# Attention rows 5 and 6: the scan's result split in two by VectorE, and Wo multiplied in three rounded products

## The chip, the cores and the metric

The kernel runs on one core of one Trainium2 chip. The metric is the device time of an execution in microseconds. Before the change the median of three runs is 167.8 us (166.95 to 169.74).

## What is computed

The input `x` has 8 rows of 512 steps with 128 features. A block of three residual parts is applied: a recurrent gated feed-forward part ("FFN"), an attention part in the RWKV manner, and the same FFN again.

```python
x = x + 0.5 * ffn(layernorm(x))
x = x + attn(layernorm(x))
x = x + 0.5 * ffn(layernorm(x))

# ffn: a scan over the 8 rows, each a matrix of 512 x 128
f = sigmoid(xt @ wf.T + c @ uf.T + bf);  i = sigmoid(xt @ wi.T + c @ ui.T + bi)
g = tanh(xt @ wc.T + c @ uc.T + bc);     c = f * c + i * g
h = tanh(x @ wo.T + c_final @ uo.T + bo)

# attn: for each row, over its 512 steps
xk, xv, xr = (xn * tm + prev * (1 - tm)) for tmk, tmv, tmr
k = xk @ Wk.T;  v = xv @ Wv.T;  r = sigmoid(xr @ Wr.T)
S = decay * S + k * v            # a scan over the 512 steps
out = x + r * (S @ Wo.T)
```

## The kernel before

The 8 rows stand in SBUF as `X`. Work on a row is done either row-wise (steps on the partitions, for the layer norms) or transposed (128 features on the partitions, 512 steps in the free dimension, for products and scans). TensorE changes between the two by four transposes against an identity (`transpose4`, L895).

Nearly every product is made in three rounded products. An operand is split into a high part in the rounded 32-bit type (float32r) and a low part, the difference; `product3` (L889) then multiplies high by high (L891), low weight by high data (L892) and high weight by low data (L893) into one PSUM bank. The product with Wo in the attention is the exception: one matmul in full float32 (L1125), which the profile records as two instructions.

There are two passes. The first, from the start to about 47 us, runs the scan of the first FFN over the rows (`slot0` of every engine). In it GpSimd also prepares weights in its spare time (`mix_part`, L448): the mixed attention weights for t = 2 to 4, their high part at t = 5, their low part at t = 7. The second, from about 55 us, has nine slots (`slot1(t)` of every engine, t = 0 to 8). Slot t does the attention of row t and the second FFN's gates of row t - 1 (`tp`), and the first steps of rows further on. After it, from about 153 us, come the outputs of the second FFN.

Every engine has its own program with a fixed order, and they are tied by semaphores alone; so the order of the work on an engine is the order of the lines. In slot t = 5 or 6:

- TensorE: the k, v and r products of row t (18 matmuls), the c products of the gates of row t - 1 (`gates_c`, 9 matmuls), the Wo product into `ps_o` (L1125), the transposes of `y_rows` (L1141, signals `t2`), the transposes of `z_rows` for row t + 1, the transposes of `ro` (`attention_rows`, L1075, signals `t3`), and the x products of the gates (L1162, L1163, L1165).
- VectorE: the new FFN state `c`, its high part `c_hi` (L785) and low part `c_lo` (L789), `kv` (L810), the scan into `s_sb` (L813), the statistics of row t + 2 if there is one (`stats1`, L561 and L565; in slot 5 for row 7, in slot 6 none), `ro` = `ps_o` times `r_sb` (L827), `x_lo` (L832), `a_lo` (L717), `X` (L841), its statistics (L569, L574), and `fc` (L662).
- ScalarE: `y_rows` (L175), `r_sb` (L283), `x_hi` (L318), `a` and `a_hi` (L250, L251), the three gates (L327), `z_rows`, `k_sb` (L297).
- GpSimd: the scalars of a layer norm (L364 to L378), `res` (L494), the scalars for row t + 2 and t + 1 (`sc1_main`, `residual_scalars`, L364 to L388), and `ig` = gate 0 times gate 1 (L547), which `c` of the next slot waits for.

The wait that the Wo product has is for the scan:

```python
wait(pe, "scan", t + 1)
wait(pe, "x2", t)
t_e.matmul(ps_o[:], w_t[:, 11], s_sb[:], start=True, stop=True).then_inc(s("o_mm"), 1)
```

Of the kernel before, what the change touches and what calls it, by code (L numbers as in the profile page):

```python
# [27 lines left out]
F32 = mybir.dt.float32  # L28
F32R = mybir.dt.float32r
ALU = mybir.AluOpType  # L30
ACT = mybir.ActivationFunctionType

P = 128
T = 8
N = 512
# [3 lines left out]

WARM = 2  # L40
Y0_POOL = 1
NEGATED = [0]
ADDED = [2, 4, 6]
ADD_AT = {0: [2, 4], 2: [6]}
# [6 lines left out]
def macaron_kernel(nc, x, out, weights, vectors):  # L51
    ctx = ExitStack()
    with ctx:
        def sb(name, shape, dt=F32):
            return ctx.enter_context(nc.sbuf_tensor(name, shape, dt))

        def sem(name):
            return ctx.enter_context(nc.semaphore(name))
# [4 lines left out]
        w_t = sb("w_t", [P, len(WEIGHTS), P])  # L63
# [23 lines left out]
        a = sb("a", [P, N])  # L87
        a_hi, a_lo = sb("a_hi", [P, 2, N + 2], F32R), sb("a_lo", [P, 2, N + 2], F32R)
        k_sb, kv, s_sb = sb("k_sb", [P, N]), sb("kv", [P, N]), sb("s_sb", [P, N])
        r_sb, ro = sb("r_sb", [P, N]), sb("ro", [P, N])  # L90


# [8 lines left out]
        ps_k, ps_v, ps_r, ps_o = bank[1], bank[2], bank[3], bank[4]  # L101
# [9 lines left out]
        def s(name):  # L111
            if name not in S:
                S[name] = sem(name)
            return S[name]
# [10 lines left out]
        def wait(eng, name, value):  # L125

            if value <= 0:
                return
            eng.wait_ge(s(name), value)
# [11 lines left out]
        def flat(tile):  # L141
            return tile.rearrange("p n d -> p (n d)")
# [24 lines left out]
        def _(act):  # L167
# [48 lines left out]
            def slot0(t, par):  # L216
                first = t == 0
                for hf in range(2):
# [9 lines left out]
                    if hf == 1:  # L228
                        y0(t + 2, par, range(NT - Y0_POOL))
                    elif not first:  # L230
# [115 lines left out]
        def _(pool):  # L346
            g_e = nc.gpsimd
# [6 lines left out]
            def scalars(ln, t, par, own, done, used, tiles=slice(0, NT)):  # L354
# [9 lines left out]
                g_e.tensor_scalar(q[0], var, by, plus, ALU.mult, ALU.add).then_inc(s(own), 1)  # L364
                by_dve = ln == 2 and t in NEGATED
                count = 3 * t - (sum(n < t for n in NEGATED) if ln == 2 else 0)
                if by_dve:
# [5 lines left out]
                if by_dve:  # L373
                    wait(pool, own, count + 2)
                    wait(pool, "mean2_neg", NEGATED.index(t) + 1)
                else:
# [61 lines left out]
            def y0_rest(t, par):  # L438
# [3 lines left out]
                wait(pool, "t0", t - 1)  # L442
                for n in range(NT - Y0_POOL, NT):
                    i = g_e.tensor_scalar(y_rows[:, par, n], X[:, t, n], sc[:, 0, par, 1, n:n + 1],
# [3 lines left out]
            def mix_part(t):  # L448


                if t == 2:
                    pool.wait_ge(s("w2_loaded"), 16)
                    pool.wait_ge(s("tm_ready"), 1)
                if t in (2, 3, 4):
                    j = t - 2
                    for prev in range(2):
                        i = g_e.tensor_scalar(mix[:, 2 * j + prev], w_t[:, 8 + j],
                                              tm_rest[:, j:j + 1] if prev else V[("tmk", "tmv", "tmr")[j]], 0.0,
                                              ALU.mult, ALU.add)
                    if j == 2:  # L460
                        i.then_inc(s("mix_ready"), 1)
                if t == 5:
                    g_e.tensor_scalar(flat(mix_hi[:]), flat(mix[:]), 1.0, 0.0, ALU.mult,
                                      ALU.add).then_inc(s("mix_hi"), 1)
                if t == T - 1:
                    pool.wait_ge(s("mix_hi"), 1)
                    g_e.tensor_tensor(flat(mix_lo[:]), flat(mix[:]), flat(mix_hi[:]).bitcast(F32),
                                      ALU.subtract).then_inc(s("mix_lo"), 1)
# [85 lines left out]
        def _(dve):  # L554
            v_e = nc.vector
# [237 lines left out]
            def slot1(t, par):  # L793


                tp, qpar = t - 1, 1 - par
                now = t < T
                nxt = t + 1 < T
                nxt2 = t + 2 < T
                before = t >= 1  # L800
                before2 = t >= 2
                if before2:
                    c_new(t - 2)
                    c_high(t - 2)
                    c_rest(t - 2)

                if now:
                    wait(dve, "k", t + 1)
                    wait(dve, "v_mm", t + 1)
                    v_e.tensor_tensor(kv[:], ps_v[:], k_sb[:], ALU.mult).then_inc(s("kv"), 1)  # L810
                    wait(dve, "kv", t + 1)
                    wait(dve, "o_mm", t)
                    v_e.tensor_tensor_scan(s_sb[:], decay[:, 0:1].to_broadcast([P, N]), kv[:], 0.0,  # L813
                                           ALU.mult, ALU.add).then_inc(s("scan"), 1)
                if t == 0:
                    low_a(1, 1)
                elif t == 1:
                    dve.wait_ge(s("sc2"), 1)
                    normalise_rest(y_rows[:, 0], X[:, 0], 2, 0).then_inc(s("y2_rest"), 1)
                    front1(3, 1)  # L820
                elif nxt2:
                    stats1(t + 2, par)
                if now:
                    wait(dve, "o_mm", t + 1)
                    wait(dve, "r", t + 1)
                    wait(dve, "t3", t)
                    v_e.tensor_tensor(ro[:], ps_o[:], r_sb[:], ALU.mult).then_inc(s("ro"), 1)  # L827
                if t == 1:
                    stats1(3, 1)
                if before:  # L830
                    wait(dve, "x2_hi", tp + 1)
                    v_e.tensor_tensor(x_lo[:, tp], ps_t[:], x_hi[:, tp].bitcast(F32),  # L832
                                      ALU.subtract).then_inc(s("x2_lo"), 1)
                if before and t + 3 < T:
                    front1(t + 3, qpar)
                if nxt and before:
                    low_a(t + 1, qpar)
                if now:
                    wait(dve, "t3", t + 1)
                    wait(dve, "res1", t + 1)  # L840
                    v_e.tensor_tensor(flat(X[:, t]), ps_o[:], flat(res[:, par]), ALU.add).then_inc(s("x2"), 1)  # L841
                    wait(dve, "sc2", t - 1)
                    wait(dve, "x2", t + 1)
                    for n in range(NT):
                        bn_part(X[:, t], 2, par, n, "bn2")
                    wait(dve, "bn2", t + 1)
                    for n in range(NT):
                        aggregate_part(2, par, n, "mv2")
                    if t in NEGATED:
                        wait(dve, "mv2", t + 1)  # L850
                        v_e.tensor_scalar(sc[:, 2, par, 2], mv[:, 2, par, :, 0], -1.0, 0.0, ALU.mult,
                                          ALU.add).then_inc(s("mean2_neg"), 1)
                if before:
                    if tp == 0 or tp >= T - 2:
                        wait(dve, "gate2", GATES * tp + 2)
                        i_gate = ps_gate[0][:] if tp == T - 2 else gate[:, 0]
                        v_e.tensor_tensor(ig[:], i_gate, gate[:, 1], ALU.mult).then_inc(s("ig2"), 1)
                    wait(dve, "gate2", GATES * (tp + 1))
                    if tp == T - 2:
                        v_e.tensor_tensor(ps_gate[2][:], ps_gate[2][:], c[:], ALU.mult).then_inc(s("fc2"), 1)  # L860
                    else:
                        if tp == T - 1:
                            dve.wait_ge(s("c2_kept"), 1)
                        forget(tp, slice(0, N), fc, c).then_inc(s("fc2"), 1)

            for t in range(T + 1):
                slot1(t, t % 2)
# [18 lines left out]
        def _(pe):  # L886
            t_e = nc.tensor
# [202 lines left out]
            def slot1(t, par):  # L1090
# [23 lines left out]
                if now:  # L1114
                    if t + 4 < T:
                        wait(pe, "seed", t + 1)
                        out1_x(t + 4, False).then_inc(s("h1_mm"), 1)
                    if before:
                        wait(pe, "c2_lo", tp)
                        gates_c(tp, range(GATES))  # L1120
                    wait(pe, "scan", t + 1)
                    wait(pe, "x2", t)
                    if t == 0:
                        wait(pe, "h1", 4)
                    t_e.matmul(ps_o[:], w_t[:, 11], s_sb[:], start=True, stop=True).then_inc(s("o_mm"), 1)  # L1125
                if before:
                    if not now:
                        for n in range(4):
# [25 lines left out]
                if before:  # L1154
# [3 lines left out]
                    for g in range(GATES):  # L1158
                        if not now and g == 2:
# [6 lines left out]
                                   stop=True).then_inc(s("gate2_mm"), 1)  # L1166
# [81 lines left out]
```

## Time and profile before

| | before |
|---|---|
| median of three runs | 167.8 us (166.95 to 169.74) |
| the profiled execution | 167.67 us, of which the span is 165.9 us |
| TensorE busy | 154.5 us, 93% of the span |
| VectorE busy | 134.9 us, 81% |
| ScalarE, GpSimd busy | 110.5 us (67%), 109.4 us (66%) |
| share of TensorE in the chain that ended last | 70% |
| one slot of the second pass (104.74 to 115.92) | 11.2 us |
| the slots of rows 5 and 6, Wo product to Wo product | 10.95 and 10.94 us |

The profile's span runs from the first to the last instruction recorded; 1.77 us of the execution's time lie around it. Names: PE is TensorE, PEld its weight loads, DVE VectorE, ACT ScalarE, POOL GpSimd. L12 is line 12 of the kernel. The chain that ended last is followed back from the last instruction, at each step to what released it. A matmul's recorded end is modelled and lies past the start of the next one, so the pace of TensorE is read from start to start.

### The profile page before, as it was taken

The numbers are of one execution on the slowest core, as the hardware profiler recorded it, in microseconds if no ns is written. First come the engines' busy times: TensorE is split into PE (matmuls) and PEld (weight loads), VectorE is DVE, ScalarE is ACT, GpSimd is POOL, SyncE is SP. The second block draws the span as 40 slices with busy tenths as digits, with TensorE's granted clock in tenths as the row PEclk, the third lists the DMA queues.
The fourth block names the chain that finished last, engine by engine and source line by source line (L and its number), as shares of the span: only waits on it lengthen the run. The fifth ranks groups of instructions, "written<-read, shape, count | busy, mean of one in ns | idle before, by whom it ended". The sixth has DMA issues, their size and how long they took to land.

```text
span 165.9 us, 2928 instructions
## 1 busy us (share of the span) xinstructions
PE 154.5 (93%) x859; PEld 124.7 (75%) x859; DVE 134.9 (81%) x389; ACT 110.5 (67%) x225; POOL 109.4 (66%) x209
## 2 busy tenths in 40 slices
PE   6798899999999799999999999999999999988990
PEld 2587899999987687578788787787777775775880
DVE  2978999997987885999889799899696795856683
ACT  3648777779645694878697696796775834543660
POOL 1895778889266698858879979879889493410000
PEclk9959999999999999999999999999999999999999
DMA  5940000000000000000000000000000000000058
GB/s 181 358 158 0 6 0 2 2 4 0 0 0 6 0 0 0 0 0 4 2 0 0 2 4 2 0 0 0 0 0 4 0 0 0 4 0 0 4 205 301
DMA packets 2896, 5.18 MB, mean 31 GB/s; under 512 B 448, under 2 KB 448, under 8 KB 2880
## 3 DMA queue, kind: packets, MB, share of 16 engines
q1 hardware_dynamic: 2592, 4.72, 8.0%
q10 hardware_dynamic: 288, 0.27, 0.5%
q8 instruction: 7, 0.11, 0.3%
q14 instruction: 9, 0.07, 0.1%
HBM read 2.89 MB, written 2.10 MB: 30 GB/s over the span
## 4 chain that ended last, share of the span: by engine, by line
PE 70%; DVE 17%; POOL 4%; issue 3%; ACT 2%; DMA 2%; DVEq 0%; POOLq 0%
PE bank L891 13%; PE bank L892 13%; PE bank L893 12%; PE bank L897 8%; PE bank L1125 4%; PE bank L958 3%; PE bank L1165 3%; PE bank L1163 3%; PE bank L1162 3%; PE bank L945 2%; DVE bn L569 2%; PE bank L947 2%; DVE X L881 2%; DMA X<-x 2%; DVE c_hi L685 1%
## 5 line engine op out<-in xcount | busy, mean ns | idle before, releaser
L175 ACT ACTIVATE y_rows<-X,sc 128x128 f32<-128x128 f32 x46 | 19.3, 490 | 10.5 <-POOL sc L378 10.4
L891 PE MATMUL bank<-c_hi,wc_hi 128*128 128x256 f32 (+1 forms) x68 | 22.8, 335 | 0.2 <-DVE c_lo L689 0.2
L892 PE MATMUL bank<-c_hi,wc_lo 128*128 128x256 f32 (+1 forms) x68 | 21.7, 320 | 0.0
L893 PE MATMUL bank<-c_lo,wc_hi 128*128 128x256 f32 (+1 forms) x68 | 21.7, 319 | 0.0
L494 POOL TENSOR_SCALAR res<-x,sc 128x128 f32<-128x128 f32 x32 | 20.9, 664 | 0.2 <-POOL sc L388 0.2
L891 PE MATMUL bank<-a_hi,mix_hi 128*128 128x512 f32 (+1 forms) x52 | 20.0, 385 | 0.3 <-DVE a_lo L741 0.3
L892 PE MATMUL bank<-a_hi,mix_lo 128*128 128x512 f32 (+1 forms) x52 | 19.7, 378 | 0.0
L893 PE MATMUL bank<-a_lo,mix_hi 128*128 128x512 f32 (+1 forms) x52 | 19.6, 378 | 0.0
L224 ACT ACTIVATE gate<-bank,v_cols 128x256 f32<-128x256 f32 x42 | 16.8, 475 | 2.1 <-PE bank L893 2.1
L372 POOL TENSOR_TENSOR sc<-sc,minus_half 128x4 f32<-128x4 f32 (+1 forms) x16 | 17.2, 1073 | 1.3
L478 POOL TENSOR_TENSOR ig<-gate 128x256 f32<-128x256 f32 x16 | 11.9, 746 | 7.8 <-ACT gate L224 7.4
L327 ACT ACTIVATE gate<-bank,v_cols 128x512 f32<-128x512 f32 x19 | 13.1, 688 | 3.0 <-PE bank L1165 2.9
L891 PEld LDWEIGHTS bank<-c_hi,wc_hi 128*128 128x128 f32 x68 | 12.8, 188 | 2.3 <-DVE c_lo L789 0.8
L569 DVE BATCH_NORM_STATS2 bn<-X 128x6 f32<-128x128 f32 x60 | 13.4, 280 | 1.0 <-DVE X L841 0.5
L893 PEld LDWEIGHTS bank<-c_lo,wc_hi 128*128 128x128 f32 x68 | 12.8, 188 | 1.1
L892 PEld LDWEIGHTS bank<-c_hi,wc_lo 128*128 128x128 f32 x68 | 12.8, 188 | 0.7
L175 ACT ACTIVATE z_rows<-x,sc 128x128 f32<-128x128 f32 x29 | 12.5, 483 | 1.0 <-POOL sc L378 1.0
L945 PE MATMUL bank<-x_hi,wx_hi 128*128 128x256 f32 x48 | 12.0, 292 | 0.7 <-issue 0.7
L891 PEld LDWEIGHTS bank<-a_hi,mix_hi 128*128 128x128 f32 x52 | 9.8, 188 | 3.2 <-DVE a_lo L717 0.9
L364 POOL TENSOR_SCALAR sc<-mv 128x4 f32<-128x4 f32 (+1 forms) x16 | 5.2, 327 | 9.4 <-DVE mv L574 5.1
L893 PEld LDWEIGHTS bank<-a_lo,mix_hi 128*128 128x128 f32 x52 | 9.8, 189 | 2.0
L892 PEld LDWEIGHTS bank<-a_hi,mix_lo 128*128 128x128 f32 x52 | 9.8, 188 | 1.8
(155 smaller groups left out, 436.7 us busy)
## 6 DMA issues: line engine op xcount, KB each, us to landing
X<-x SPq DMA_DIRECT2D x8, 256.0 KB, 4.9
out<-X SPq DMA_DIRECT2D x8, 256.0 KB, 2.2
w_t<-weights SPq DMA_DIRECT2D x2, 256.0 KB, 4.9
w_t<-weights ACTq DMA_DIRECT2D x1, 256.0 KB, 3.8
v_cols<-vectors ACTq DMA_DIRECT2D x1, 5.5 KB, 2.9
```

The lines of the kernel that those rows point to most:

```text
L175: i = sc_e.activation(dst[:, n], src[:, n], ACT.Identity, scale=sc[:, ln, par, scale_at, n:n + 1], bias=sc[:, ln, par, bias_at, n:n + 1])
L224: sc_e.activation(gate[:, g, cols], ps_half[hf][g][:, :HALF], gate_fn[g], bias=bias(t, g)).then_inc(s(f"gate1_{hf}"), 1)
L327: sc_e.activation(dst, ps_gate[g][:], gate_fn[g], bias=bias(tp, g)).then_inc(s("gate2"), 1)
L372: g_e.tensor_tensor(q[1], q[0], minus_half[:, tiles], ALU.pow).then_inc(s(own), 1)
L478: g_e.tensor_tensor(ig[:, cols], gate[:, 0, cols], gate[:, 1, cols], ALU.mult).then_inc(s(f"ig1_{hf}"), 1)
L494: i = g_e.tensor_scalar(res[:, par, n], x_row[:, n], sc[:, 1, par, 5, n:n + 1], sc[:, 1, par, 6, n:n + 1], ALU.mult, ALU.add)
L569: i = v_e.bn_stats(bn[:, ln, par, n], src[:, n])
L891: t_e.matmul(dst, w_hi, r_hi, start=start, stop=False, skip_group_check=shared)
L892: t_e.matmul(dst, w_lo, r_hi, start=False, stop=False, skip_group_check=shared)
L893: return t_e.matmul(dst, w_hi, r_lo, start=False, stop=stop, skip_group_check=shared)
L897: i = t_e.transpose(dst[:, n * P:(n + 1) * P], src[:, n], ident[:])
L945: t_e.matmul(ps[g], wx_hi[:, g], x_hi[:, t, cols], start=True, stop=False)
```

## The change

For rows t = 5 and 6 (`SPLIT`) VectorE makes, behind the scan, a high part `s_hi` of `s_sb` (a copy into float32r) and a low part `s_lo` (a subtraction). TensorE multiplies in three products (`wo_hi` by `s_hi`, `wo_lo` by `s_hi`, `wo_hi` by `s_lo`) in place of the full one; the first waits for `s_hi`, the third for `s_lo`. GpSimd makes `wo_hi` and `wo_lo`, of 128 columns each, once, at t = 6 of the first pass. The other six rows keep the full product.

```diff
--- before.py
+++ after.py
@@ -39,6 +39,7 @@
 
 WARM = 2
 Y0_POOL = 1
+SPLIT = [5, 6]
 NEGATED = [0]
 ADDED = [2, 4, 6]
 ADD_AT = {0: [2, 4], 2: [6]}
@@ -87,6 +88,8 @@
         a = sb("a", [P, N])
         a_hi, a_lo = sb("a_hi", [P, 2, N + 2], F32R), sb("a_lo", [P, 2, N + 2], F32R)
         k_sb, kv, s_sb = sb("k_sb", [P, N]), sb("kv", [P, N]), sb("s_sb", [P, N])
+        wo_hi, wo_lo = sb("wo_hi", [P, P], F32R), sb("wo_lo", [P, P], F32R)
+        s_hi, s_lo = sb("s_hi", [P, N], F32R), sb("s_lo", [P, N], F32R)
         r_sb, ro = sb("r_sb", [P, N]), sb("ro", [P, N])
 
 
@@ -459,6 +462,11 @@
                                               ALU.mult, ALU.add)
                     if j == 2:
                         i.then_inc(s("mix_ready"), 1)
+                if t == 6:
+                    g_e.tensor_scalar(wo_hi[:], w_t[:, 11], 1.0, 0.0, ALU.mult, ALU.add).then_inc(s("wo_hi"), 1)
+                    pool.wait_ge(s("wo_hi"), 1)
+                    g_e.tensor_tensor(wo_lo[:], w_t[:, 11], wo_hi[:].bitcast(F32),
+                                      ALU.subtract).then_inc(s("wo_lo"), 1)
                 if t == 5:
                     g_e.tensor_scalar(flat(mix_hi[:]), flat(mix[:]), 1.0, 0.0, ALU.mult,
                                       ALU.add).then_inc(s("mix_hi"), 1)
@@ -812,6 +820,11 @@
                     wait(dve, "o_mm", t)
                     v_e.tensor_tensor_scan(s_sb[:], decay[:, 0:1].to_broadcast([P, N]), kv[:], 0.0,
                                            ALU.mult, ALU.add).then_inc(s("scan"), 1)
+                    if t in SPLIT:
+                        wait(dve, "scan", t + 1)
+                        v_e.tensor_copy(s_hi[:], s_sb[:]).then_inc(s("s_hi"), 1)
+                        wait(dve, "s_hi", SPLIT.index(t) + 1)
+                        v_e.tensor_tensor(s_lo[:], s_sb[:], s_hi[:].bitcast(F32), ALU.subtract).then_inc(s("s_lo"), 1)
                 if t == 0:
                     low_a(1, 1)
                 elif t == 1:
@@ -1122,7 +1135,15 @@
                     wait(pe, "x2", t)
                     if t == 0:
                         wait(pe, "h1", 4)
-                    t_e.matmul(ps_o[:], w_t[:, 11], s_sb[:], start=True, stop=True).then_inc(s("o_mm"), 1)
+                    if t in SPLIT:
+                        pe.wait_ge(s("wo_lo"), 1)
+                        wait(pe, "s_hi", SPLIT.index(t) + 1)
+                        t_e.matmul(ps_o[:], wo_hi[:], s_hi[:], start=True, stop=False)
+                        t_e.matmul(ps_o[:], wo_lo[:], s_hi[:], start=False, stop=False)
+                        wait(pe, "s_lo", SPLIT.index(t) + 1)
+                        t_e.matmul(ps_o[:], wo_hi[:], s_lo[:], start=False, stop=True).then_inc(s("o_mm"), 1)
+                    else:
+                        t_e.matmul(ps_o[:], w_t[:, 11], s_sb[:], start=True, stop=True).then_inc(s("o_mm"), 1)
                 if before:
                     if not now:
                         for n in range(4):
```

## Rows read from the trace of the kernel before

**Rows 1.** The profile page: span, busy time of each engine, granted TensorE clock.
```profile
span 165.9 us, 2928 instructions
...
PE 154.5 (93%) x859; PEld 124.7 (75%) x859; DVE 134.9 (81%) x389; ACT 110.5 (67%) x225; POOL 109.4 (66%) x209
...
PEclk9959999999999999999999999999999999999999
```

**Rows 2.** The page's chain that ended last: share of the span by engine.
```profile
PE 70%; DVE 17%; POOL 4%; issue 3%; ACT 2%; DMA 2%; DVEq 0%; POOLq 0%
```

**Rows 3.** The chain of waits in order of time, 100 to 142 us: start, us, what.
```profile
115.69 0.23 PE bank L893
115.92 0.86 PE bank L1125 x2
```

**Rows 4.** Timeline of VectorE, row 5: start us, us, line, tiles, [idle before <-releaser].
```profile
114.14 1.28 DVE L813 TENSOR_TENSOR_SCAN s_sb<-decay,kv 128x512 f32<-128x512 f32 x1
115.34 0.84 DVE L561 BATCH_NORM_STATS2 bn<-x 128x6 f32<-128x128 f32 x4
...
116.81 0.69 DVE L827 TENSOR_TENSOR ro<-bank,r_sb 128x512 f32<-128x512 f32 x1 [0.22 <-PE bank L1125]
117.88 0.69 DVE L832 TENSOR_TENSOR x_lo<-bank,x_hi 128x512 fp32r<-128x512 f32 x1 [0.38 <-ACT x_hi L318]
119.22 0.69 DVE L717 TENSOR_TENSOR a_lo<-a,a_hi 128x512 fp32r<-128x512 f32 x1 [0.64 <-ACT a_hi L251]
```

**Rows 5.** Timeline of TensorE around the Wo product of rows 5 and 6.
```profile
115.75 1.02 PE L1125 MATMUL bank<-s_sb,w_t 128*128 128x512 f32 x2
116.61 0.60 PE L897 MATMUL bank<-ident,y_rows 128*128 128x128 f32 x4
...
117.56 0.66 PE L897 MATMUL bank<-ident,ro 128*128 128x128 f32 x4
117.97 0.48 PE L1162 MATMUL bank<-x_hi,wx_hi 128*128 128x512 f32 x1
118.29 0.40 PE L1163 MATMUL bank<-x_hi,wx_lo 128*128 128x512 f32 x1
118.63 0.50 PE L1165 MATMUL bank<-x_lo,wx_hi 128*128 128x512 f32 x1
118.97 0.40 PE L1162 MATMUL bank<-x_hi,wx_hi 128*128 128x512 f32 x1
...
126.71 1.02 PE L1125 MATMUL bank<-s_sb,w_t 128*128 128x512 f32 x2
127.56 0.60 PE L897 MATMUL bank<-ident,y_rows 128*128 128x128 f32 x4
```

**Rows 6.** Timeline of VectorE, the second half of slot 6.
```profile
121.82 0.72 DVE L662 TENSOR_TENSOR fc<-gate,c 128x512 f32<-128x512 f32 x1
...
123.30 0.43 DVE L785 CAST c_hi<-c 128x512 fp32r<-128x512 f32 x1
123.76 0.69 DVE L789 TENSOR_TENSOR c_lo<-c,c_hi 128x512 fp32r<-128x512 f32 x1
...
125.09 1.28 DVE L813 TENSOR_TENSOR_SCAN s_sb<-decay,kv 128x512 f32<-128x512 f32 x1
```

**Rows 7.** Timeline of ScalarE: the copy that VectorE's subtraction at 117.88 waits for.
```profile
117.25 0.60 ACT L318 ACTIVATE x_hi<-bank 128x512 fp32r<-128x512 f32 x1 [1.17 <-PE bank L897]
```

**Rows 8.** Timeline of GpSimd in slot 6.
```profile
120.14 0.19 POOL L388 TENSOR_SCALAR sc<-sc 128x4 f32<-128x4 f32 x1
120.69 1.29 POOL L547 TENSOR_TENSOR ig<-gate 128x512 f32<-128x512 f32 x1 [0.37 <-issue]
122.07 0.52 POOL L364 TENSOR_SCALAR sc<-mv 128x4 f32<-128x4 f32 x1
```

**Rows 9.** Timeline of GpSimd, first pass: after row 6 of the first FFN.
```profile
45.47 0.73 POOL L478 TENSOR_TENSOR ig<-gate 128x256 f32<-128x256 f32 x1 [1.35 <-ACT gate L224]
```

**Rows 10.** One line's instructions: GpSimd's products of 128 columns, ns min/median/max.
```profile
L457 POOL TENSOR_SCALAR mix<-w_t,v_cols x3: 378/378/379, 25.3 to 35.2; 128x128 f32<-128x128 f32 x3
```

## Prediction

> **What bounds the kernel now.** I read four views, in this order. The page first: TensorE is busy 93% of the span, VectorE 81% [rows 1], and 70% of the chain that ended last is TensorE's [rows 2]. That is a mean over stages, so next the chain in order of time around rows 5 and 6: it stays on TensorE from product to product and passes through the Wo product, 0.86 us each [rows 3]. Third, the engines' timelines around that product. The reader is to see two things there. In row 5 VectorE is nearly as late as TensorE: the scan ends at 114.14 + 1.28 = 115.42, only 0.33 before the Wo product starts at 115.75, and before `ro` VectorE was idle for just 0.22 [rows 4, 5]. In row 6 the scan ends at 125.09 + 1.28 = 126.37, 0.34 before 126.71 [rows 5, 6]. Last, GpSimd's timeline, for what its added work meets.
>
> **What TensorE gives up and gains.** The full product takes 0.86 from its start to the next one's (115.75 to 116.61, 126.71 to 127.56 [rows 5]). A rounded product of 128x512 takes 0.23 in the stream [rows 3]; three take 0.70. If nothing waits, TensorE gains 0.16 a row, 0.32 in both. Each of the three loads its weights, but so do all others at that pace.
>
> A gain a little larger comes from the Trainium skill, "VectorE: DVE Perf Modes", "The TRN2 errata": it gives a matmul 6 + columns cycles, that is 518 / 2.4 GHz = 0.216 us, as an estimate 0.65 for three and 0.42 gained in both rows. The trace has 0.23; I keep the trace's.
>
> **What VectorE adds.** The copy `s_hi` has a twin, the copy of `c` into `c_hi`, SBUF to SBUF, same size and types: 0.43. The subtraction has a twin in `c_lo`: 0.69. Behind a result that it must wait for on its own engine an instruction starts 0.03 later (123.30 + 0.43 = 123.73, next at 123.76) [rows 6]. So `s_lo` ends 0.03 + 0.43 + 0.03 + 0.69 = 1.18 after the scan. TensorE sees a VectorE result after 0.06: `x_lo` ended at 117.88 + 0.69 = 118.57 and its product started at 118.63 [rows 4, 5]. After such a stop the next instruction comes 0.34 later (118.63 to 118.97), not 0.23 [rows 5]. **The transposes behind the Wo product can therefore start no sooner than 1.18 + 0.06 + 0.34 = 1.58 after the end of the scan.** That sum, not 0.70, is the new length.
>
> The same page's cycle table has 58 + elements/2 cycles for a copy and 58 + elements for a subtraction at 0.96 GHz; as an estimate 0.33 and 0.59, 0.20 less a row, and the result below would be about 0.4 us slower in place of 0.8. The twins show 0.43 and 0.69 [rows 6], and the page itself says that this formula is too low for single operations; I go by the twins.
>
> **Row 5.** The transposes start at 115.42 + 1.58 = 117.00 instead of 116.61: +0.39. The second product is no issue (`s_hi` ends at 115.88, the first two products run at about 115.94 and 116.28, done before `s_lo` at 116.60). From the transposes of `y_rows` the delay goes on to `x_hi` on ScalarE, which waited for them at 117.25 [rows 7]: +0.4 as well, then `a_hi`, which `a_lo` waited for on VectorE (idle 0.64 [rows 4]): +0.4. So VectorE's order behind `a_lo` runs 0.4 late.
> There is a second path. On VectorE the statistics of row 7 are queued behind `s_lo` and are now 1.18 late. They were done 0.22 before `ro` at 116.81 [rows 4], at 116.59; now at 117.77. `ro` waits no more for TensorE but for its place in the queue. Independent instructions overlap by 0.08 (scan end 115.42, next at 115.34 [rows 4]), so it starts at 117.69, +0.88. Its transposes followed at 117.56, 0.06 behind its end; now 118.44. Then the x products at 118.85 and 119.17; `x_lo` is back to back with `ro` (118.30 to 118.99), so its product no longer stops: 119.40, the next 119.64 instead of 118.97 [rows 5]. TensorE leaves row 5 with +0.67, VectorE with +0.4. VectorE's idle 0.22 + 0.38 + 0.64 = 1.24 [rows 4] has swallowed its 1.18.
>
> **Row 6.** TensorE would reach the Wo product at 126.71 + 0.67 = 127.38 and, unhindered, the transposes at 127.38 + 0.70 = 128.08. VectorE's scan ends at 126.37 + 0.40 = 126.77, so the transposes start at 126.77 + 1.58 = 128.35 against 127.56 [rows 5]: +0.79. This bound overrides the +0.67. No statistics stand between `s_lo` and `ro` in slot 6, so `ro` follows the product as before and everything behind it, row 7 with its full product and the outputs, is late by the same 0.79. I find no slack after it: in slot 7 TensorE is bound as before, by the same order.
>
> **GpSimd.** In the first pass it adds one product and one subtraction of 128 columns behind `ig` of row 6. It then sat idle for 1.35 before the `ig` of row 7 [rows 9]. The product: 0.38 [rows 10]. The subtraction is not in the trace: below by 0.38, above by `ig`'s 0.73 for 256 columns with two inputs [rows 9]. I take 0.5; at the worst 0.38 + 0.1 + 0.73 = 1.21 still fits. Cost 0; without that cover the row's `ig` and so the recurrence would be late by the excess.
> In slot 6 its scalars of row 7 wait for the 1.18 late statistics: L388 ends at 120.33 + 1.18 = 121.51 instead of 120.33, and `ig` runs at about 121.59 to 122.88. `c` needs it at the end of `fc`, 121.82 + 0.40 + 0.72 + 0.03 = 122.97 [rows 6, 8]. It is hidden, by 0.1 only. The four new semaphores and one more wait at the product are met long before or sit ahead of the late one; 0, at most some 0.05 each.
>
> **Sum.** 167.67 (the profiled execution; the median is 167.8) + 0.39 + 0.40 = 168.46. I say **168.5 us**, 0.8 slower; that lies within 2%, about what a measurement of this kernel can tell from no change.
>
> **Rivals.**
> *TensorE's gain counts, not slower.* If `s_lo` comes before the third product's place, 115.75 + 0.47 = 116.22, the gain stands: 167.67 - 0.32 = 167.35. For that the scan must end by 116.22 - 0.06 - 1.18 = 114.98, or the split must be 0.44 shorter in row 5. Against it: 115.42 [rows 4], and twins of the same size and types. Chance 0.12; intermediate lengths give 167.4 to 168.2.
> *VectorE becomes the bound.* If its idle time is not to be had, both rows pay all of 1.18 us: 167.67 + 2.36 = 170.0. For: in row 5 the idle 1.24 exceeds 1.18 by 0.06. Against: that idle time lies on the right side of the added work [rows 4], and row 6 has no statistics to be late. Chance 0.13.
> *GpSimd is late with `ig`.* Small GpSimd operations are longer beside some VectorE work: L364 is 0.52 at 122.07 against 0.19 for a like one at 120.14 [rows 8]. If two of those that shift are stretched by 0.33, `ig` ends 0.66 later, 0.57 past its cover; `c`, the scan and the split follow: 168.46 + 0.57 = 169.0. Chance 0.13. The Trainium skill, "GPSIMD Engine Reference", "Key points", says that GpSimd shares SBUF interfaces with VectorE and contends with its instructions that have two SBUF inputs or run in a 2-port mode; by that rule `s_hi` and `s_lo` are such work. The trace agrees as far as the 0.52 goes.
> *The clock.* TensorE's granted clock is full, 2.4 GHz, from the fourth of the page's 40 slices on [rows 1]. A slice is 165.9 / 40 = 4.15 us; one at 1.2 GHz does the work of 2.07 and so adds 2.07 (170.5), two add 4.1 (172.6). The stops added are 0.1 to 0.5 long, like the one at 118.63 [rows 5] that left the clock full. Chance 0.05.
>
> **Chances.** Forecast (168.1 to 168.8) 0.57, the rivals 0.12, 0.13, 0.13, 0.05. The range of 8 in 10 takes in the first rival's 167.35 and most of the second, and the difference between the medians of two sets of runs: 167.3 to 169.8. Faster by over 2% (under 164.4): no mechanism, 0.02. Slower by over 2% (over 171.2): the clock and what I overlooked, 0.05. Within: 0.93.
>
> **What the profile after would show.** TensorE: from the first Wo product to the transposes of `y_rows` 1.06 us in row 5 (115.94 to 117.00) and 0.97 in row 6 (127.38 to 128.35) in place of 0.86, with a stop on `s_lo` in both. VectorE: `ro` of row 5 without idle time before it; before `ro` of row 6 about 0.6 of idle time, behind `s_lo` (127.95 to 128.55). Slot 5 to 6 longer by 0.4 to 0.7, slot 6 to 7 by what is left of 0.8, all else as long as before. Wrong would be: `ig` of GpSimd as what `c` waits for (third rival); no stop on `s_lo` (first); a copy or subtraction of other lengths than 0.43 and 0.69; a changed first pass.

## The result and the profile after

The changed kernel takes 169.18 us (median of four, 168.86 to 170.76) against 167.42 for the kernel before beside it. The ratio of fast executions is 1.0129, interval 1.0082 to 1.0176; it is higher than the 1.0105 of the two medians because it leaves out a slow execution of the kernel before, 169.74. Five more rounds gave 1.014 (1.0089 to 1.019). The profiled execution took 169.4 us, span 167.6.

The page of the changed kernel, lines that answer to [rows 1, 2]:

```profile
span 167.6 us, 2940 instructions
...
PE 154.9 (92%) x861; PEld 123.7 (74%) x861; DVE 138.5 (83%) x393; ACT 110.5 (66%) x225; POOL 112.5 (67%) x211
...
PEclk9999999999999999999999999999999999999999
...
PE 52%; DVE 31%; issue 5%; ACT 3%; DMA 3%; POOL 2%; DVEq 0%; SPq 0%; POOLq 0%; ACTq 0%
```

TensorE is hardly busier, VectorE and GpSimd are busier by 3.6 and 3.1 us, and the chain that ended last has moved from TensorE (70% to 52%) to VectorE (17% to 31%). The clock is full in every slice, so it was not the clock. (In the kernel before, the third slice stood at 5 [rows 1]; that is ahead of everything compared below.)

Line numbers have moved: the products of `product3` are L904 to L906, the transposes L910, `fc` is L670, `ig` L555, `res` L502. VectorE's timeline answers to [rows 4, 6]:

```profile
114.03 1.28 DVE L821 TENSOR_TENSOR_SCAN s_sb<-decay,kv 128x512 f32<-128x512 f32 x1
115.35 0.51 DVE L825 CAST s_hi<-s_sb 128x512 fp32r<-128x512 f32 x1
115.90 0.82 DVE L827 TENSOR_TENSOR s_lo<-s_sb,s_hi 128x512 fp32r<-128x512 f32 x1
116.64 0.86 DVE L569 BATCH_NORM_STATS2 bn<-x 128x6 f32<-128x128 f32 x4
...
117.83 0.66 DVE L840 TENSOR_TENSOR ro<-bank,r_sb 128x512 f32<-128x512 f32 x1
...
122.31 1.47 DVE L670 TENSOR_TENSOR fc<-gate,c 128x512 f32<-128x512 f32 x1
123.82 0.69 DVE L787 TENSOR_TENSOR c<-fc,ig 128x512 f32<-128x512 f32 x1
...
126.33 1.28 DVE L821 TENSOR_TENSOR_SCAN s_sb<-decay,kv 128x512 f32<-128x512 f32 x1
127.65 0.51 DVE L825 CAST s_hi<-s_sb 128x512 fp32r<-128x512 f32 x1
128.19 0.82 DVE L827 TENSOR_TENSOR s_lo<-s_sb,s_hi 128x512 fp32r<-128x512 f32 x1
129.61 0.69 DVE L840 TENSOR_TENSOR ro<-bank,r_sb 128x512 f32<-128x512 f32 x1 [0.60 <-PE bank L1144]
```

The reader is to see three things. The copy takes 0.51 and the subtraction 0.82, not the 0.43 and 0.69 of their twins. `ro` of row 5 has no idle time before it. And `fc` between the Wo products of rows 5 and 6 takes 1.47 us where it took 0.72 [rows 6]. (The prediction and the expectations count it to slot 6, where its `c` is made; in VectorE's program it is the last instruction of slot 5, and `ig` too is the last of GpSimd's.) TensorE's timeline answers to [rows 5]:

```profile
116.01 0.47 PE L1141 MATMUL bank<-s_hi,wo_hi 128*128 128x512 f32 x1 [0.20 <-DVE s_hi L825]
116.32 0.40 PE L1142 MATMUL bank<-s_hi,wo_lo 128*128 128x512 f32 x1
116.77 0.50 PE L1144 MATMUL bank<-s_lo,wo_hi 128*128 128x512 f32 x1
117.11 0.60 PE L910 MATMUL bank<-ident,y_rows 128*128 128x128 f32 x4
...
118.54 0.66 PE L910 MATMUL bank<-ident,ro 128*128 128x128 f32 x4 [0.40 <-DVE ro L840]
...
119.51 0.39 PE L1186 MATMUL bank<-x_lo,wx_hi 128*128 128x512 f32 x1
119.73 0.40 PE L1183 MATMUL bank<-x_hi,wx_hi 128*128 128x512 f32 x1
...
128.30 0.47 PE L1141 MATMUL bank<-s_hi,wo_hi 128*128 128x512 f32 x1 [0.19 <-DVE s_hi L825]
128.61 0.40 PE L1142 MATMUL bank<-s_hi,wo_lo 128*128 128x512 f32 x1
129.06 0.51 PE L1144 MATMUL bank<-s_lo,wo_hi 128*128 128x512 f32 x1
129.41 0.60 PE L910 MATMUL bank<-ident,y_rows 128*128 128x128 f32 x4
```

GpSimd's answers to [rows 8]:

```profile
113.80 3.24 POOL L502 TENSOR_SCALAR res<-x,sc 128x128 f32<-128x128 f32 x4
...
118.00 0.20 POOL L367 TENSOR_SCALAR sc<-mv 128x4 f32<-128x4 f32 x1 [0.96 <-DVE mv L573]
...
119.94 0.52 POOL L386 TENSOR_SCALAR sc<-mv 128x4 f32<-128x4 f32 x1
...
121.79 0.19 POOL L391 TENSOR_SCALAR sc<-sc 128x4 f32<-128x4 f32 x1
121.94 1.29 POOL L555 TENSOR_TENSOR ig<-gate 128x512 f32<-128x512 f32 x1
```

The scalars of row 7 wait 0.96 for the statistics (L573), `ig` starts at 121.94 instead of 120.69, and `fc` on VectorE ends at 123.78, 0.55 after `ig`. Two pieces of the chain in order of time show that the long `fc` and the `c` behind it are what the end waited for:

```profile
122.39 1.40 DVE fc L670
...
123.82 0.70 DVE c L787
```

**A stretch to compare by.** Executions differ by up to 2 us before the second pass already: the Wo product of row 0 starts between 61.02 and 63.12. I therefore compare W4 to W7, the time from the start of the Wo product of row 4 to that of row 7 in TensorE's timeline. Before it is 137.64 - 104.58 = 33.06; after, 139.50 - 104.48 = 35.02, **1.96 more**; in the run of five rounds, 139.29 - 104.27 = 35.02 again. From W7 to the end of the span it is 28.26 before and 28.10 after.

This stretch is not the whole cost. From the Wo product of row 0 to that of row 3 the two kernels agree (31.61 and 31.63), but from row 3 to row 4, ahead of any split, it is 104.58 - 93.41 = 11.17 before and 104.48 - 93.01 = 11.47 after, **0.30 more**. The lines behind row 3's product, VectorE and then GpSimd:

```profile
99.14 1.16 DVE L670 TENSOR_TENSOR fc<-gate,c 128x512 f32<-128x512 f32 x1
```

```profile
98.46 1.29 POOL L555 TENSOR_TENSOR ig<-gate 128x512 f32<-128x512 f32 x1 [1.01 <-issue]
```

`ig` has 1.01 of idle time before it where it had 0.73 (98.57, shown below), and `fc` takes 1.16 instead of 0.87. The interval is 11.46 to 11.50 in all eleven runs of kernels whose GpSimd makes `wo_hi` and `wo_lo`, also in the one that splits nothing on VectorE, and 11.19 in the one experiment without them. ScalarE's gates are not later there, and the profile names nothing that GpSimd waited for; why its `ig` comes later is open. From the Wo product of row 0 to the end the change costs 106.2 - 104.1 = 2.1 us (1.96 + 0.30, less 0.16), which is what a ratio of 1.0129 means, 2.2 us.

### The profile page after: what moved, and what is told of

It reads as the page before. It is cut to its first block, busy times and chain, and to the rows that moved or that the text cites. A ratio compares the mean times of both kernels' runs of the same rounds, so it can differ in the third digit from the quotient of the medians.

```text
span 167.6 us, 2940 instructions
## 1 busy us (share of the span) xinstructions
PE 154.9 (92%) x861; PEld 123.7 (74%) x861; DVE 138.5 (83%) x393; ACT 110.5 (66%) x225; POOL 112.5 (67%) x211
## 4 chain that ended last, share of the span: by engine, by line
PE 52%; DVE 31%; issue 5%; ACT 3%; DMA 3%; POOL 2%; DVEq 0%; SPq 0%; POOLq 0%; ACTq 0%
PE bank L904 10%; PE bank L905 9%; PE bank L906 9%; PE bank L910 7%; DVE bn L577 4%; DMA w_t<-weights 3%; PE bank L1146 3%; PE bank L1186 2%; DVE c_hi L693 2%; DVE bank L689 2%; PE bank L1183 2%; PE bank L1184 2%; DVE x_lo L603 2%; DVE mv L582 2%; DVE X L894 2%
## 5 line engine op out<-in xcount | busy, mean ns | idle before, releaser
L904 PE MATMUL bank<-c_hi,wc_hi 128*128 128x256 f32 (+1 forms) x68 | 23.0, 339 | 0.4 <-DVE c_lo L797 0.2
L502 POOL TENSOR_SCALAR res<-x,sc 128x128 f32<-128x128 f32 x32 | 22.2, 706 | 0.2 <-POOL sc L391 0.2
L906 PE MATMUL bank<-c_lo,wc_hi 128*128 128x256 f32 (+1 forms) x68 | 21.7, 319 | 0.0
L904 PE MATMUL bank<-a_hi,mix_hi 128*128 128x512 f32 (+1 forms) x52 | 20.0, 385 | 0.3 <-DVE a_lo L749 0.3
L906 PE MATMUL bank<-a_lo,mix_hi 128*128 128x512 f32 (+1 forms) x52 | 19.6, 378 | 0.0
L904 PEld LDWEIGHTS bank<-c_hi,wc_hi 128*128 128x128 f32 x68 | 12.8, 188 | 3.2 <-DVE c_lo L797 1.8
L906 PEld LDWEIGHTS bank<-c_lo,wc_hi 128*128 128x128 f32 x68 | 12.8, 188 | 1.1
L904 PEld LDWEIGHTS bank<-a_hi,mix_hi 128*128 128x128 f32 x52 | 9.8, 188 | 3.2 <-DVE a_lo L725 0.9
L906 PEld LDWEIGHTS bank<-a_lo,mix_hi 128*128 128x128 f32 x52 | 9.8, 189 | 2.0
```

The costliest lines, as they stand in the source:

```text
L502: i = g_e.tensor_scalar(res[:, par, n], x_row[:, n], sc[:, 1, par, 5, n:n + 1], sc[:, 1, par, 6, n:n + 1], ALU.mult, ALU.add)
L904: t_e.matmul(dst, w_hi, r_hi, start=start, stop=False, skip_group_check=shared)
L906: return t_e.matmul(dst, w_hi, r_lo, start=False, stop=stop, skip_group_check=shared)
```

## The experiments

| kernel | W4 to W7 | against 33.06 | `fc` between rows 5 and 6 | ratio (interval) |
|---|---|---|---|---|
| changed | 35.02 | +1.96 | 1.47 | 1.0129 (1.0082 to 1.0176) |
| changed, five more rounds | 35.02 | +1.96 | 1.46 | 1.014 (1.0089 to 1.019) |
| split in row 5 alone | 34.40 | +1.34 | 1.46 | 1.013 (1.0054 to 1.0207) |
| split in row 6 alone | 33.67 | +0.61 | 0.71 | 1.0073 (1.0037 to 1.0109) |
| before, `ig` late | 33.65 | +0.59 | 1.29 | 1.0062 (1.0023 to 1.0101) |
| changed, `fc` from PSUM | 34.54 | +1.48 | 0.66 | 1.0168 (1.0107 to 1.0228) |
| changed, `res` of row 6 after the split | 34.75 | +1.69 | 1.46 | one execution |
| changed, third product later | 34.80 | +1.74 | 1.62 | one execution |
| changed, GpSimd's order swapped | 34.51 | +1.45 | 0.94 | one execution |
| split in rows 6 and 7, `fc` from PSUM | 34.09 | +1.03 | 0.66 | 1.0101 (1.0055 to 1.0147) |
| TensorE's part alone | 32.76 | -0.30 | 0.72 | one execution |
| VectorE's part alone | 34.13 | +1.07 | 1.43 | one execution |

Each ratio contains the 0.30 between rows 3 and 4 as well, except that of "before, `ig` late". The theory H ("hold") was formed on the trace after: `fc` cannot finish until 0.55 after a GpSimd `ig` that runs beside it. Its rivals were that `c` merely waits for `ig`'s semaphore (D), and that only TensorE's stops at the Wo product count (S).

**One row at a time.** `SPLIT = [5]`, and `SPLIT = [6]`.

> The split is done in row 5 alone. Theory H (hold): the statistics of row 7 push GpSimd's ig in slot 6 back by about 1.2 us, and fc on VectorE, which reads two tiles in SBUF, ends only 0.55 us after ig's recorded end; so fc lasts about 1.45 us in slot 6, and row 5 alone costs 1.2 to 1.4 us, against some 1.95 for both rows (span 167.2 to 167.4 against 165.9, ratio about 1.007 to 1.008). Rival S (only the stops of TensorE at the Wo product count): row 5 costs what its transposes behind the Wo product were late by, 0.6 us, and row 6 as much; ratio about 1.0035.

> The split is done in row 6 alone, where no statistics stand behind it on VectorE. Theory H: ig of slot 6 is as before, fc lasts 0.72 us as before, and the row costs only 1.18 + 0.21 (the copy 0.51 and the subtraction 0.82 instead of 0.43 and 0.69) + 0.40 - 0.34 - 0.86, about 0.6 us: ratio about 1.0035. Rival: if the cost of the change lies in the split itself wherever it stands, this run costs half of the whole change, about 0.9 us, and as much as the split in row 5 alone.

The two costs, 1.34 and 0.61, add up to 1.95 of the 1.96. Row 5's 1.34 can be read at `fc` in the changed kernel: it starts 0.59 later (122.31 - 104.48 = 17.83 from W4 against 121.82 - 104.58 = 17.24), and it is 0.75 longer. Row 5 costs more than twice row 6, which S had excluded. In row 6 alone the stops are all: TensorE starts the product 0.35 later, since it waits for `s_hi` (126.59 - 104.11 = 22.48 from W4 against 126.71 - 104.58 = 22.13), and goes from there to the transposes in 127.69 - 126.59 = 1.10 instead of 0.86. (The measured ratio of row 5 alone, 1.013, is above the 1.009 that 1.34, the 0.30 and the 0.18 that came back behind W7 add up to, but its interval contains this; the noise of whole executions is too large to rank the two.)

**`ig` late, with no split.** The kernel before, with one instruction more on GpSimd in slot 5:

```diff
+                if t == 5:
+                    g_e.tensor_tensor(root[:], two[:], minus_half[:], ALU.pow)
                 if before and 0 < tp < T - 2:
```

> The kernel before, with no split: one more GpSimd instruction (a power of 128x4, about 1.0 us, into a tile that nobody reads) ahead of ig in slot 5, whose result c of slot 6 needs. ig should start about 0.8 us later and end at about 122.8. Theory H: fc starts at its place, about 121.8, and is stretched to some 1.5 us; c follows at about 123.4, and all is late by about 0.75 us (ratio about 1.0045). Rival D (only the semaphore counts): fc lasts 0.7 us, c starts 0.03 us after ig's end at about 122.8, and the time grows by 0.2 us at most.

VectorE and then GpSimd of this kernel, at that `fc`:

```profile
121.04 1.29 DVE L666 TENSOR_TENSOR fc<-gate,c 128x512 f32<-128x512 f32 x1
122.36 0.69 DVE L783 TENSOR_TENSOR c<-fc,ig 128x512 f32<-128x512 f32 x1
```

```profile
120.49 1.29 POOL L551 TENSOR_TENSOR ig<-gate 128x512 f32<-128x512 f32 x1
```

`ig` ends at 121.78 and `fc` at 122.33, 0.55 later; D wanted `fc` 0.7 long and `c` at 121.81. The stretch grew by 0.59, as much as `ig` was late (0.57, once this execution's earlier start, 0.77, is taken off). I had expected 0.8 and 0.75: back to back with the scalars the added instruction cost less.

The hold was already in the kernel before. VectorE, then GpSimd, there, behind the Wo products of rows 2, 3 and 4:

```profile
87.72 0.87 DVE L662 TENSOR_TENSOR fc<-gate,c 128x512 f32<-128x512 f32 x1
...
99.54 0.87 DVE L662 TENSOR_TENSOR fc<-gate,c 128x512 f32<-128x512 f32 x1
...
110.72 0.87 DVE L662 TENSOR_TENSOR fc<-gate,c 128x512 f32<-128x512 f32 x1
```

```profile
86.75 1.29 POOL L547 TENSOR_TENSOR ig<-gate 128x512 f32<-128x512 f32 x1 [0.73 <-issue]
...
98.57 1.29 POOL L547 TENSOR_TENSOR ig<-gate 128x512 f32<-128x512 f32 x1 [0.73 <-issue]
...
109.75 1.29 POOL L547 TENSOR_TENSOR ig<-gate 128x512 f32<-128x512 f32 x1 [0.59 <-issue]
```

Each `fc` ends 0.55 after `ig`: 88.59 and 88.04, 100.41 and 99.86, 111.59 and 111.04. Behind row 5's it was 122.54 and 121.98 [rows 6, 8], where the hold cost only 0.03 and so looked like none.

**`fc` with one input in PSUM.** ScalarE leaves gate 2 of row 4 in its bank:

```diff
-                        dst = ps_gate[g][:] if tp == T - 2 and g != 1 else gate[:, g]
+                        dst = ps_gate[g][:] if tp == T - 2 and g != 1 or tp == 4 and g == 2 else gate[:, g]
...
+                    elif tp == 4:
+                        v_e.tensor_tensor(fc[:], ps_gate[2][:], c[:], ALU.mult).then_inc(s("fc2"), 1)
```

> The changed kernel, but the gate that fc multiplies stays in PSUM for row 4 (slot 5 to 6), so that fc reads one tile in SBUF and one in PSUM. Theory H with the cause in fc's two SBUF inputs: fc lasts 0.7 us in spite of ig running beside it, c starts 0.03 to 0.1 us after ig's end, some 0.5 us sooner than in the changed kernel, and the kernel gains about 0.5 us on it (ratio to the kernel before about 1.008 in place of 1.011). Rival: if VectorE is held by any GpSimd work beside it, or c's late start is by the semaphore, fc stays at 1.4 us or c's start does not move, and the time stays that of the changed kernel.

VectorE, then GpSimd:

```profile
124.01 0.66 DVE L875 TENSOR_TENSOR fc<-bank,c 128x512 f32<-128x512 f32 x1
125.03 0.71 DVE L787 TENSOR_TENSOR c<-fc,ig 128x512 f32<-128x512 f32 x1 [0.36 <-POOL ig L555]
```

```profile
123.63 1.29 POOL L555 TENSOR_TENSOR ig<-gate 128x512 f32<-128x512 f32 x1
```

`fc` takes 0.66 with `ig` running beside it from start to end, and `c` now waits for `ig` itself (ends 124.92, `c` at 125.03). The stretch is 0.48 shorter than the changed kernel's, the 0.5 expected. Whole executions did not show it: this kernel's ratio is 1.0168, and its profiled execution had lost 1.7 us on the changed kernel's before row 4. So the hold needs both of `fc`'s inputs in SBUF. With an input in PSUM `c` behaves as D says; with both in SBUF it did not, in the changed kernel and with `ig` late.

**GpSimd's order.** In slot 5 the scalars of row 6 go ahead of those of row 7:

```diff
+                if t == 5:
+                    residual_scalars(t + 1, qpar)
                 if nxt2:
                     sc1_main(t + 2, par)
-                if nxt:
+                if nxt and t != 5:
                     residual_scalars(t + 1, qpar)
```

> The changed kernel, but in slot 5 GpSimd makes the residual scalars of row 6 (about 1.7 us, their inputs long ready) ahead of the scalars of row 7, which wait for the delayed statistics. Theory H: ig starts when its gates are there, 0.4 to 0.5 us sooner than in the changed kernel, fc shrinks from 1.47 to about 1.0 us and still ends 0.55 after ig, and the stretch from the Wo product of row 4 to that of row 7 shrinks by about 0.45 from 35.0. Rival (fc is long for another reason than ig, or the cost comes by another way than ig): fc and the stretch do not move.

```profile
123.26 0.94 DVE L672 TENSOR_TENSOR fc<-gate,c 128x512 f32<-128x512 f32 x1
```

```profile
122.35 1.30 POOL L557 TENSOR_TENSOR ig<-gate 128x512 f32<-128x512 f32 x1 [0.63 <-ACT gate L330]
```

`ig` now waits for its gate, ends at 123.65, `fc` at 124.20: 0.55 again. The stretch shrinks by 0.51. So 0.51 of the cost of row 5 takes this road: `s_lo`, the statistics of row 7 behind it, GpSimd's scalars, `ig`, `fc`. The rest takes another. Counted from W4, `ig` is at 16.11 before, 16.94 here and 17.46 in the changed kernel: 0.83 of its lateness stays, because its gates are late too. ScalarE's three gates start 14.59 after W4 before, 15.46 in the changed kernel and 15.48 here. They wait for the x products of TensorE, which stand behind the transposes of `ro` (118.54, idle 0.40 for `ro`), and `ro` stands behind the same statistics in VectorE's queue. This second road is read from the timelines; no experiment cut it.

**VectorE's part alone and TensorE's part alone.** In the first the split stands and TensorE keeps the full product. In the second it is the other way round: no split on VectorE, and `c_hi` and `c_lo` as operands, so that the kernel leaves the scan's result out of these two rows' Wo product:

```diff
-                        wait(pe, "s_hi", SPLIT.index(t) + 1)
-                        t_e.matmul(ps_o[:], wo_hi[:], s_hi[:], start=True, stop=False)
+                        t_e.matmul(ps_o[:], wo_hi[:], c_hi[:], start=True, stop=False)
...
-                        wait(pe, "s_lo", SPLIT.index(t) + 1)
-                        t_e.matmul(ps_o[:], wo_hi[:], s_lo[:], start=False, stop=True).then_inc(s("o_mm"), 1)
+                        t_e.matmul(ps_o[:], wo_hi[:], c_lo[:], start=False, stop=True).then_inc(s("o_mm"), 1)
```

> VectorE's part alone: the copy and the subtraction stand in rows 5 and 6, but TensorE makes the full product of s_sb as before and waits for neither. Theory H: row 6 costs nothing (TensorE waits 1.4 us longer than VectorE there); row 5 costs through the statistics of row 7, GpSimd's ig and fc, which ends 0.55 after ig: ig about 1.2 us later, fc about 1.5 us long, TensorE stops for c_lo in slot 6, and the stretch from Wo of row 4 to Wo of row 7 is 1.1 us longer than 33.06 (0.9 to 1.3). Rival S: without the stops on s_hi and s_lo the added VectorE work is hidden, at most 0.3 us.

> TensorE's part alone: in rows 5 and 6 three rounded products, but with c_hi and c_lo, which are long ready, in the place of s_hi and s_lo, and no split on VectorE (the kernel leaves the scan's result out of these two rows' Wo product). Theory: TensorE's own gain is 0.86 - 0.70 = 0.16 us a row, and with nothing to wait for it shows in the time: the stretch from the Wo product of row 4 to that of row 7 is 0.3 us shorter than the 33.06 of the kernel before. Rival: the rest of the slot takes the gain back (VectorE's scan and ro then come last), and the stretch stays within 0.05 of 33.06.

Both came out as expected: +1.07, and -0.30. In the first, VectorE behind row 5's product:

```profile
123.69 1.43 DVE L670 TENSOR_TENSOR fc<-gate,c 128x512 f32<-128x512 f32 x1 [0.24 <-ACT gate L330]
125.15 0.69 DVE L787 TENSOR_TENSOR c<-fc,ig 128x512 f32<-128x512 f32 x1
```

So the three products are worth what they promise, 0.30 in two rows (the 0.30 lost between rows 3 and 4 takes all of it back: 104.0 from the Wo product of row 0 to the end against 104.1), and the two VectorE instructions cost 1.07 even when nobody waits for their results.

**The split's own length.** In slot 6 GpSimd starts `res` only after `s_lo`:

```diff
+                if t == 6:
+                    pool.wait_ge(s("s_lo"), 2)
                 if now:
                     res1(t, par)
```

> The changed kernel, but in slot 6 GpSimd begins res only when s_lo is done, so that no GpSimd work runs beside the copy s_hi and the subtraction s_lo of row 6. Theory (VectorE and GpSimd hold each other up at the SBUF): in row 6 s_hi takes 0.43 and s_lo 0.69 us as their twins do, in row 5 still 0.51 and 0.82; res of row 6 takes 2.64 instead of 3.24; the stretch from the Wo product of row 4 to that of row 7 is 0.2 us shorter than the changed kernel's 35.0. Rival (these two instructions are simply longer than their twins, by their tiles or types): 0.51 and 0.82 in both rows, and no gain.

```profile
115.20 0.51 DVE L827 CAST s_hi<-s_sb 128x512 fp32r<-128x512 f32 x1
115.75 0.82 DVE L829 TENSOR_TENSOR s_lo<-s_sb,s_hi 128x512 fp32r<-128x512 f32 x1
...
127.44 0.43 DVE L827 CAST s_hi<-s_sb 128x512 fp32r<-128x512 f32 x1
127.90 0.69 DVE L829 TENSOR_TENSOR s_lo<-s_sb,s_hi 128x512 fp32r<-128x512 f32 x1
```

With `res` beside it (row 5) the split is 0.51 and 0.82, without (row 6) 0.43 and 0.69; the stretch is 0.27 shorter. On GpSimd's side four `res` instructions take 3.24 us beside the split (113.80 above) and 2.64 in slot 5 of the kernel before. In slot 6 here I had expected 2.64 too; they took 1.76:

```profile
128.70 1.76 POOL L502 TENSOR_SCALAR res<-x,sc 128x128 f32<-128x128 f32 x4 [2.74 <-DVE s_lo L829]
```

The single `res` instructions of the changed kernel's row 5, in narrow windows of its timeline, show why:

```profile
114.24 1.34 POOL L502 TENSOR_SCALAR res<-x,sc 128x128 f32<-128x128 f32 x1
...
115.57 0.61 POOL L502 TENSOR_SCALAR res<-x,sc 128x128 f32<-128x128 f32 x1
...
116.16 0.88 POOL L502 TENSOR_SCALAR res<-x,sc 128x128 f32<-128x128 f32 x1
```

Alone one takes 0.44 to 0.46. The first of these starts beside the scan and ends 0.27 after it (115.58 and 115.31). The copy `s_hi` starts while that one runs and ends 0.28 after it; the next `res` ends 0.32 after `s_hi`; `s_lo` ends 0.54 after that `res`; the last `res` ends 0.32 after `s_lo`. Each of these instructions is held by the one it started beside, as `fc` is by `ig`. The scan itself holds GpSimd: that is the part of the 2.64 that was gone once `res` began behind `s_lo`.

**The third product behind the transposes of `y_rows`.** TensorE does four transposes between the second and the third product.

> The changed kernel, but TensorE does the third product (which waits for s_lo) behind the transposes of y_rows, so that it no longer stops there. Theory H: nothing is gained, within 0.15 us: in row 5 ig on GpSimd waits for the statistics of row 7 and not for the product, in row 6 the product's end and so ro come about 0.1 us later than in the changed kernel. Rival S (the stops of TensorE on s_lo are the cost): the transposes of y_rows start about 0.55 us sooner in each row and the stretch from the Wo product of row 4 to that of row 7 shrinks by 0.4 to 1.0 us.

The stretch shrank by 0.22, more than H's 0.15 and far less than S's 0.4 to 1.0. Row 5 brought 0.10, from the Wo product of row 5 to that of row 6: 128.78 - 116.59 = 12.19 against 128.30 - 116.01 = 12.29 after. Row 6 brought 0.12 (11.08 against 11.20), where I had expected a loss of 0.1.

**A version that might win.** The split in rows 6 and 7, which have no statistics behind it, with `fc` of rows 4 and 5 from PSUM.

> The split in rows 6 and 7, which have no statistics behind it, and the gate that fc multiplies left in PSUM for rows 4 and 5, so that fc is not held by ig and the scans of rows 6 and 7 end some 0.5 us sooner against TensorE. Theory: s_hi is then ready before TensorE comes to the Wo product and the stop on s_lo is at most 0.3 us; each row costs between 0 and 0.15 us less than a full product or as much, in all the kernel is level with the one before, -0.3 to +0.3 us. Rival: if the split costs 0.6 us a row wherever it stands, the stretch from the Wo product of row 4 to that of row 7 alone is 0.6 us longer than the 33.06 of the kernel before.

It lost. The stretch is 1.03 longer, because the wait of row 7's product for its own `s_hi` is in it as well as row 6; up to the transposes of `y_rows` in slot 7 the two rows cost (140.37 - 105.18) - (138.50 - 104.58) = 1.27, about 0.63 a row. I had expected the scans to end 0.5 sooner. They did not, since behind row 5 of the kernel before `fc` was held by 0.03 only: `c` started at 123.13 here and would have at 122.57 + 0.60 = 123.17. No version with the same result ran faster than the kernel before.

## Why the prediction was right, and where it was short

The time, 169.18, lies in the range of 167.3 to 169.8, the direction was right, and the change is within 2%. The likeliest time, 168.5, was 0.7 short, and the cost in the trace was 1.96 between W4 and W7, 2.1 in all, where the sum had 0.79. That 169.18 still lies in the range is partly luck: the upper end, 169.8, was set for the rival of VectorE as the bound, which did not happen, and not for what cost the rest. By its steps:

- *TensorE's gain of 0.16 a row*: right, 0.30 in both rows with nothing to wait for.
- *The new length behind the scan, 1.58*: the mechanism was right (TensorE stopped for `s_hi` and for `s_lo` in both rows, the stop after `s_lo` cost 117.11 - 116.77 = 0.34 as forecast), the size was off. The twins that I took run without GpSimd's `res` beside them; here 0.51 and 0.82 stand for 0.43 and 0.69, so that the sum is 1.79: scan end 115.31, transposes 117.11, 1.80. In row 6: 127.61 to 129.41, 1.80.
- *Row 5, `ro`*: it started at 117.83 behind the statistics with no idle time, as forecast (117.69), and `x_lo`'s product no longer stopped (119.51 to 119.73).
- *"GpSimd ... It is hidden, by 0.1 only"*: this step failed. Two errors met in it. `ig` came at 121.94 instead of 121.59 (or 0.45 later, as this execution was 0.10 ahead): the statistics were 0.24 later than forecast (0.21 of it the longer split), one small GpSimd instruction took 0.52 beside `a_lo` instead of 0.19, and 0.12 came back where I had put a gap ahead of `ig`. (The 0.52 is one more hold: the instruction started beside `a_lo`, which ended at 120.40, and ended at 120.46.) And `c` was said to need only `ig`'s end, while in truth `fc` is held until 0.55 after it. With `ig` ending at 122.88 as forecast, that alone would have made `c` 0.49 later. Together VectorE's scan of row 6 was late by 127.61 - 126.37 + 0.10 = 1.34 instead of 0.40: 0.94 more, and with the 0.21 of the longer split in row 6, 1.15. The 0.79 and 1.15 make 1.94 of the 1.96.
- *The third rival* (GpSimd late with `ig`, 169.0, chance 0.13) named the right place. It had the wrong instruction stretched: it let GpSimd's small ones grow by 0.66, whereas they grew by 0.33, and 0.49 of the 0.94 was VectorE's `fc`. Its row, L364 at 0.52, was the visible half of the same thing; the other half, `fc` of 0.87 behind rows 2 to 4 against 0.72 behind row 5, stood in the same timeline and I did not ask why.
- *VectorE as the bound on both rows* (170.0): no; before `ro` of row 6 there was idle time of 0.60, as forecast, and row 6 alone costs 0.61 and not 1.18.
- *The first pass*: `wo_hi` and `wo_lo` took 0.30 and 0.46 us and `ig` behind them still waited 0.49 for its gate: hidden, as forecast. But "all else as long as before" was wrong: every kernel with these two instructions loses 0.30 between rows 3 and 4 of the second pass. It stands in no term of the sum, and its cause is open.
- *"late by the same 0.79"*, nothing given back: about so. From W7 to the end 0.16 came back. In slot 7 VectorE had stood idle for 0.46 ahead of the row's statistics in the kernel before, and for 0.46 and 0.47 in the two experiments that add nothing to VectorE's program; in the ten traces with a split on VectorE it is 0.10. I have no cause for it.

The Trainium skill, "GPSIMD Engine Reference", "Key points", cited for the third rival, names VectorE instructions with two SBUF inputs or in a 2-port mode as those that contend with GpSimd. The trace agrees on the first kind (`fc` and `s_lo`). For the second there is `s_hi`, a copy from SBUF to SBUF, 0.43 alone and 0.51 beside `res`; that it runs in such a mode no row names, though it is faster than the 0.69 of the subtraction. The trace agrees too for `fc` with one input in PSUM, which is not held (0.66). The page gives no size, and the size was what mattered.

## What to carry to other kernels

Work taken off the busiest engine is only worth something if what replaces it does not lie behind the last result it waits for: here the scan ended 0.33 us ahead of the product, and 1.4 us of splitting went in between to save 0.16 a row. When an instruction is put into an engine's fixed order, follow everything queued behind it to the other engines; 0.75 of the 1.34 that row 5 costs came by way of statistics that were nobody's bound: they made GpSimd's scalars late and, through `ro` and the gates, its `ig`, and `ig` held `fc`. And where one kind of instruction has two durations in a profile (0.72 and 0.87), find out what ran beside it before costing anything next to it at zero.

## What the runs showed of the hardware that I had not expected

A VectorE `tensor_tensor` of 128x512 with both inputs in SBUF that starts while GpSimd runs a `tensor_tensor` of the same kind is not slowed in proportion but held: in all 62 such pairs of `ig` and `fc` in the thirteen traces it ended 0.54 to 0.56 us after GpSimd's recorded end, whether it had started 0.15 or 1.07 us before that end. Alone it takes 0.69. With one input in PSUM it took 0.66 beside the same instruction. GpSimd's `tensor_scalar` of 128x128 and VectorE's copy and subtraction, 0.51 and 0.82 instead of 0.43 and 0.69, look in their sums as if they shared; one by one they hold each other in turn. One pattern fits all of them: an instruction that starts beside one of the other engine ends its own time alone, less about 0.15 us (0.13 to 0.18), after the end of that one (`fc` 0.69 and 0.55, `s_lo` 0.69 and 0.54, `s_hi` 0.43 and 0.28, `res` 0.45 and 0.27 to 0.32). Only for `fc` was the moment of its start varied; the others start at nearly the same moment in every trace, and a copy or a subtraction against an `ig` was not tried.
